# Attention parts in two partition halves, dummy products in waits, and values in four parts

## The chip, the cores and the metric

The kernel runs as one program on the eight cores of a Trainium2 chip. Two cores share one of the four sequences: both read all 512 tokens of it, and in the last block each keeps the 256 that it owns. Nothing is exchanged between cores. The metric is the device time of the slowest core in microseconds.

## The reference

Four transformer blocks follow one another on x of 4 x 512 x 256 float32, each modulated by a condition vector. Block 0 has one attention head of 256; blocks 1 to 3 have 16 heads of 16. Cut to what the change touches:

```python
# block 1 (block 2 alike)
scores = jnp.einsum('bqgrh,bkgh->bgrqk', q, k) * (1.0 / np.sqrt(HD))
a = jax.nn.softmax(scores, axis=-1)
out = jnp.einsum('bgrqk,bkgh->bqgrh', a, v).reshape(b, n, d)
...
# block 3
scores = jnp.einsum('bqhd,bkhd->bhqk', q, k) / np.sqrt(hd).astype(np.float32)
scores = scores - torus_dist[:, None, :, :] * torus_scale[None, :, None, None]
scores = jnp.where(pad, NEG_INF, scores)
attn = jax.nn.softmax(scores, axis=-1)
```

Each block ends with a projection, a second norm and an MLP of 1024.

## The kernel before

Each engine has its own program, written out by hand, and semaphores tie them together. Tokens go through in two chunks of 256 (`c`), weights and activations are split into a rounded high and a low part, and a product is three products of these.

**The ring.** A head has 16 values. For a score, q and k are each laid in three parts of 16 partitions: `KR = 3 * HD = 48` partitions hold q as (high, high, low) and k as (high, low, high). `stage` has them with all heads side by side, and `load_k` and `load_q` (lines 348 to 356) move each part, for 16 heads, into `k_ring` and `q_ring`: six DMAs of 256 KB a chunk, in pieces of 1 KB. The other 80 partitions of both rings are there as well: the q ring is cleared by GpSimd (line 524) and the k ring gets selector rows, from a copy in DRAM (`sel_scr`, lines 327 and 374). Four of them, from partition 64 on (`SHIFT`), pick for each head the shift that stands in the same rows of `q_ring`. All score products contract over 128 partitions.

**Attention of blocks 1 and 2.** 64 units a block: a *peak* product (`peak`, lines 697 to 716) gives scores of 128 queries, whose maxima DVE takes (`peak_max`); they are turned (`turn_shift`), copied by ScalarE (`keep_shift`) and spread by SyncE into the shift rows (`spread_shift`, line 362), one DMA for each group of 8 units. Then the scores are computed again with keys on the partitions (`turned_scores`, line 755), with the shift in them, ScalarE takes the exponential, and `values` (line 768) multiplies by v, four heads in four groups of 32 columns. `attention` runs `STEPS` = 64 + 8 + 4 steps; step s has peak 12 + s, turned scores of unit s - 8 and, every second time, values of unit s - 12. The first 12 peaks, `early_peaks`, stand ahead of the steps, partly before the projections of the second chunk. So steps 0 to 7 (the lead) have peaks only, 8 to 51 both, and 52 to 75 no peaks. Peaks rotate over three PSUM banks (`PK`), turned scores over two (`TS`).

**The last block** (`attention3`) has scores with 512 columns (`scores3`, line 853), a distance bias added and reduced on DVE (`max3`), the exponential (`exp3`), a transpose on TensorE (`turn3`, line 861) and copies on ScalarE and DVE (`copy3`). When the 8 units of a group are done, `values3` issues its 16 products in one burst (line 880). A mask row is one more row of the k ring.

**Dummies.** `keep_warm` (line 581) issues products of ones into a bank that is not in use; a product of float32 shows as two instructions. `WARM` has their numbers by place; there are 6 before the first early peak of blocks 1 and 2.

## Time and profile before

| | us |
|---|---|
| median of 3 runs | 475.43 |
| lowest, highest | 473.62, 476.56 |
| the profiled execution | 475.69 |
| its span, slowest core (4) | 473.9 |
| spans of the other cores | 468.0 to 473.6 |
| PE, DVE, ACT, POOL busy | 381.5, 272.1, 217.9, 156.4 |

The span runs from the first to the last instruction of the slowest core. PE is TensorE, DVE VectorE, ACT ScalarE, POOL GpSimd, SPq the queue of SyncE. Products overlap, so the busy time of PE is the union of their spans and not a sum. `128*128` is rows by columns of the array that a product uses.

### The profile page before, as it was taken

The numbers are of one execution on the slowest core, as the hardware profiler recorded it, in microseconds if no ns is written. First come the engines' busy times: TensorE is split into PE (matmuls) and PEld (weight loads), VectorE is DVE, ScalarE is ACT, GpSimd is POOL, SyncE is SP. The second block draws the span as 40 slices with busy tenths as digits, with TensorE's granted clock in tenths as the row PEclk, the third lists the DMA queues.
The fourth block names the chain that finished last, engine by engine and source line by source line (L and its number), as shares of the span: only waits on it lengthen the run. The fifth ranks groups of instructions, "written<-read, shape, count | busy, mean of one in ns | idle before, by whom it ended". The sixth has DMA issues, their size and how long they took to land. (4 is left out here: it accounts for less than half of the span.)

```text
span 473.9 us, 7388 instructions; the slowest of 8 cores (468.0 to 473.9 us)
## 1 busy us (share of the span) xinstructions
PE 381.5 (81%) x2758; PEld 303.2 (64%) x2758; DVE 272.1 (57%) x611; ACT 217.9 (46%) x464; POOL 156.4 (33%) x240
## 2 busy tenths in 40 slices
PE   7789869956589999998938589999999807877767
PEld 6678558855466666587938466665688705545466
DVE  1842695535467766446526667775266606988342
ACT  3374321510136566744603156558645205967333
POOL 0893593000026501913011048106450105655010
PEclk9799995996759999999968589999999965979999
DMA  7996000891863400000471942200000697000000
GB/s 202 325 313 185 0 1 0 190 143 23 100 125 106 143 3 3 3 12 0 53 83 30 104 137 90 71 3 6 1 9 1 75 117 230 2 1 0 1 0 24
DMA packets 14223, 34.55 MB, mean 73 GB/s; under 512 B 1626, under 2 KB 10459, under 8 KB 12444
## 3 DMA queue, kind: packets, MB, share of 16 engines
q1 hardware_dynamic: 13372, 33.29, 32.6%
q10 hardware_dynamic: 816, 0.79, 1.6%
q8 instruction: 22, 0.36, 0.3%
q14 instruction: 13, 0.11, 0.1%
HBM read 24.90 MB, written 0.95 MB: 55 GB/s over the span
## 5 line engine op out<-in xcount | busy, mean ns | idle before, releaser
L1090 ACT ACTIVATE probsT<-ps 128x512 f32<-128x512 f32 x128 | 70.0, 594 | 38.4 <-PE ps L755 37.5
L428 POOL TENSOR_TENSOR rstd<-veps,neg_half 128x2 f32<-128x2 f32 x15 | 10.5, 700 | 165.8 <-DVE veps L1319 142.0
L1429 DVE TENSOR_REDUCE neg_part<-ps 128x2 f32<-128x512 f32 x64 | 41.2, 685 | 36.3 <-PE ps L708 36.3
L755 PE MATMUL ps<-q_ring,k_ring 128*128 128x256 f32 x256 | 53.5, 301 | 4.3 <-DMA q_ring<-shift 3.6
L708 PE MATMUL ps<-k_ring,q_ring 128*128 128x256 f32 x128 | 32.6, 387 | 29.7 <-issue 17.4
L1436 DVE TENSOR_REDUCE neg_max<-ps 128x1 f32<-128x512 f32 x64 | 42.6, 686 | 19.7 <-PE ps L716 19.7
L755 PEld LDWEIGHTS ps<-q_ring,k_ring 128*128 128x128 f32 x256 | 45.0, 199 | 11.9 <-ACT probsT L1090 4.6
L1151 ACT ACTIVATE hid_hi<-ps,vec 128x256 fp32r<-128x256 f32 x56 | 26.5, 474 | 50.0 <-PE ps L923 50.0
L708 PEld LDWEIGHTS ps<-k_ring,q_ring 128*128 128x128 f32 x128 | 25.7, 268 | 35.7 <-issue 18.4
L458 POOL TENSOR_TENSOR w_lo<-w,w_hi 128x256 fp32r<-128x256 f32 x64 | 47.4, 772 | 0.0
L1030 ACT ACTIVATE h_hi<-hf 128x256 fp32r<-128x256 f32 x30 | 12.5, 418 | 62.1 <-DVE hf L1339 61.6
L768 PE MATMUL ps<-probsT,v_aug 128*32 128x256 f32 x512 | 40.5, 391 | 0.7 <-ACT shift L1083 0.7
L1558 DVE TENSOR_TENSOR hid_lo<-ps,hid_hi 128x256 fp32r<-128x256 f32 x56 | 23.4, 422 | 30.1 <-ACT ps L1152 30.1
L923 PE MATMUL ps<-h_hi,w_hi 128*128 128x256 f32 x112 | 34.9, 311 | 7.0 <-DVE hid_lo L1558 6.2
L934 PE MATMUL ps<-w_hi,hid_hi 128*128 128x256 f32 x112 | 33.0, 295 | 2.6 <-DVE hid_lo L1558 2.6
L1119 ACT ACTIVATE probs<-probs,neg_max 128x512 f32<-128x512 f32 x32 | 23.1, 722 | 25.0 <-DVE neg_max L1509 25.0
L1509 DVE CUSTOM_DVE_ANT_0 probs<-dist_h,ps 128x512 f32<-128x512 f32 x32 | 21.3, 675 | 20.8 <-PE ps L853 20.8
L934 PE MATMUL ps<-w_lo,hid_hi 128*128 128x256 f32 x112 | 32.3, 289 | 0.0
L934 PE MATMUL ps<-w_hi,hid_lo 128*128 128x256 f32 x112 | 32.3, 288 | 0.0
L923 PE MATMUL ps<-h_lo,w_hi 128*128 128x256 f32 x112 | 32.1, 287 | 0.0
L923 PE MATMUL ps<-h_hi,w_lo 128*128 128x256 f32 x112 | 32.1, 287 | 0.0
L853 PE MATMUL ps<-k_ring,q_ring 128*128 128x512 f32 x32 | 17.3, 554 | 15.8 <-DMA k_ring<-stage 14.6
(160 smaller groups left out, 977.1 us busy)
## 6 DMA issues: line engine op xcount, KB each, us to landing
w<-in_w SPq DMA_DIRECT2D x8, 1024.0 KB, 10.2
k_ring<-stage SPq DMA_DIRECT2D x18, 256.0 KB, 7.0
ada_rest<-in_ada_w SPq DMA_DIRECT2D x1, 3584.0 KB, 30.2
w_qkv<-in_wqkv SPq DMA_DIRECT2D x4, 768.0 KB, 7.6
q_ring<-stage SPq DMA_DIRECT2D x12, 256.0 KB, 11.4
k_ring<-sel_rows SPq DMA_DIRECT2D x1, 2560.0 KB
w_o<-in_wo SPq DMA_DIRECT2D x3, 512.0 KB, 3.6
rows<-in_rows SPq DMA_DIRECT2D x1, 1152.0 KB, 16.3
```

The costliest lines, as they stand in the source:

```text
L458: last = TT(lp, wp, hp, ALU.subtract)
L708: last = mm(ps[:, bank, NC * j:NC * (j + 1)], q_ring[:, 0, i, P * qt:P * (qt + 1)], k_ring[:, i, toks(half)], start=True, stop=True)
L755: last = mm(ps[:, TS[u % 2], NC * j:NC * (j + 1)], k_ring[:, i, P * kt:P * (kt + 1)], q_ring[:, c, i, :], start=True, stop=True)
L768: last = mm(ps[Q4 * j:Q4 * (j + 1), OB, 0:NC], v_aug[:, kt, gg % G * GH + j, :], probsT[:, (u + j // 2) % PT, NC * (j % 2):NC * (j % 2 + 1 ...
L923: last = mm(ps[:, PK[f % 2], 0:NC], w[:, t, P * f:P * (f + 1)], a[:, c, t, :], start=(k == 0), stop=(k == len(terms) - 1))
L934: last = mm(ps[:, MLP_BANK[c], D * i:D * (i + 1)], a[:, f % RING, tok], w[:, f, :], start=(f == 0 and k == 0 and i == 0), stop=(f == FT - ...
L1090: A(probsT[:, u % PT, :], ps[:, TS[u % 2], :], ACT.Exp).then_inc(S["exp_done"], 1)
L1119: A(probs3[:, u % P3, :], probs3[:, u % P3, :], ACT.Exp, bias=neg_max3[:, u:u + 1], scale=-1.0, accum_out=den3[:, u % CT, u // CT:u // CT ...
L1151: A(hid_hi[:, f % RING, :], ps[:, PK[f % 2], 0:NC], GELU[l], bias=b)
L1429: V.tensor_reduce(neg_part[:, half, g, qt, 2 * pair:2 * (pair + 1)], ps[:, bank, :].rearrange("p (j n) -> p j n", j=2), AX.X, ALU.max, neg ...
L1436: V.tensor_reduce(neg_max[:, gg, qt, j:j + 1], ps[:, bank, :], AX.X, ALU.max, negate=True).then_inc(S["max_done"], 1)
L1558: TT(hid_lo[:, f % RING, :], ps[:, PK[f % 2], 0:NC], hid_hi[:, f % RING, :], ALU.subtract).then_inc(S["hid_split"], 1)
```

## The change

The rings have two halves: partitions 0 to 47 hold the parts of heads 0, 2, 4, ..., partitions 64 to 111 those of heads 1, 3, 5, .... Each half has one more row, 48 or 112: ones in `k_ring`, the shift of each head in `q_ring` (in the last block the mask in `k_ring` and ones in `q_ring`). Peaks contract over 48 partitions and turned scores over 49, peaks and turned scores alternate between the halves in opposite phase, and the order of heads in a group follows. The selector rows, the zero rows and the clearing are gone, every part load and every shift is two DMAs, `ada_rest` no longer lies in the q ring. Dummies: 38 and 30 instead of 6 before the first early peak of blocks 1 and 2, 15 before the wait for chunk 1's k parts, one in each step of the lead, 54 before the last block's wait for its parts. `values3` issues its 16 products as four parts in four steps; `LAG3N` and ScalarE's `take_out` follow.

```diff
 U = 2 * G * GU
 KR = 3 * HD
 SHIFT = 2 * Q4
+HALF_P = P // 2
+HS = H // 2
 MASK_BIG = 2.0 ** 100
 L = 4
...
 NORM_AT, QKV_AT = 3, 5
-WARM = (16, 8, 3, 6, 4, 4, 8, 5)
+WARM = (16, 8, 3, {1: 38, 2: 30}, 4, 4, 8, 5)
+WARM_SECOND = 15
+WARM_LAST = 54
+LAG3V = NT - 1
...
+LAG3N = 7
 LAG3T, LAG3E = 4, 2
...
             def load_k(l, c):
-                for r, part, ready in ((0, 0, "k_rounded"), (2, 0, "k_rounded"), (1, 1, "k_split")):
+                for n, part, ready in ((0, 0, "k_rounded"), (2, 0, "k_rounded"), (1, 1, "k_split")):
                     sp.wait_ge(S[ready], seq(l, c))
-                    sp.dma_start(k_ring[HD * r:HD * (r + 1), :, toks(c)].bitcast(F32), head_parts(2 + part, c)).then_inc(k_loaded[c], 16)
+                    for r in range(2):
+                        at = HALF_P * r + HD * n
+                        sp.dma_start(k_ring[at:at + HD, :, toks(c)].bitcast(F32), head_parts(2 + part, r, c)).then_inc(k_loaded[c], 16)
             def load_q(l, c):
-                for r, part, ready in ((0, 0, "q_rounded"), (1, 0, "q_rounded"), (2, 1, "q_split")):
+                for n, part, ready in ((0, 0, "q_rounded"), (1, 0, "q_rounded"), (2, 1, "q_split")):
                     sp.wait_ge(S[ready], seq(l, c))
-                    sp.dma_start(q_ring[HD * r:HD * (r + 1), c, :, :].bitcast(F32), head_parts(part, c)).then_inc(q_loaded[c], 16)
+                    for r in range(2):
+                        at = HALF_P * r + HD * n
+                        sp.dma_start(q_ring[at:at + HD, c, :, :].bitcast(F32), head_parts(part, r, c)).then_inc(q_loaded[c], 16)
             def spread_shift(l, gg):
                 sp.wait_ge(S["shift_kept"], group(l, gg))
                 c, g = gg // G, gg % G
-                sp.dma_start(q_ring[SHIFT:SHIFT + GH, c, GH * g:GH * (g + 1), :].bitcast(F32),
-                             shift[SHIFT:SHIFT + GH, :].bitcast(F32).unsqueeze(1).broadcast_to([GH, GH, NC])).then_inc(S["shift_set"], 16)
-            def zero_row(rows, n):
-                return sel_scr[0:1, 0:GH * NC].unsqueeze(1).broadcast_to([rows, n, GH * NC])
+                for r in range(2):
+                    at = HALF_P * r + KR
+                    sp.dma_start(q_ring[at:at + 1, c, 2 * g:2 * (g + 1), :].bitcast(F32),
+                                 shift[SHIFT + r:SHIFT + GH:2, :].bitcast(F32)).then_inc(S["shift_set"], 16)
             load_qkv(1)
             for l in range(1, L):
...
                     sp.wait_ge(S["gates_ready"], 1)
                     sp.wait_ge(S["sel_kept"], 16)
-                    sp.dma_start(k_ring[KR:P, :, :].bitcast(F32).rearrange("r (g j) n -> r g (j n)", g=G),
-                                 sel_scr[0:P - KR, :].unsqueeze(1).broadcast_to([P - KR, G, GH * N])).then_inc(S["sel_loaded"], 16)
-                    sp.wait_ge(S["q_cleared"], 1)
+                    for r in range(2):
+                        at = HALF_P * r + KR
+                        sp.dma_start(k_ring[at:at + 1, :, :].bitcast(F32), one_row.unsqueeze(1).broadcast_to([1, HS // GH, GH * N])).then_inc(S["sel_loaded"], 16)
                     sp.wait_ge(S["mask_formed"], 1)
                     sp.dma_start(mask_scr, mask_row[:]).then_inc(S["mask_stored"], 16)
-                else:
+                if l == LAST:
                     sp.wait_ge(S["proj_done"], seq(l - 1, 1))
-                    if l < LAST:
-                        sp.dma_start(q_ring[SHIFT:SHIFT + GH, :, :, :].bitcast(F32).rearrange("r c (g j) n -> r (c g) (j n)", g=G),
...
-                if l == LAST:
                     sp.wait_ge(S["mask_stored"], 16)
-                    sp.dma_start(k_ring[SHIFT:SHIFT + 1, :, :].bitcast(F32),
-                                 mask_scr.unsqueeze(1).broadcast_to([1, H, N])).then_inc(S["mask_loaded"], 16)
+                    for r in range(2):
+                        at = HALF_P * r + KR
+                        sp.dma_start(q_ring[at:at + 1, 0, :, :].bitcast(F32), one_row).then_inc(S["sel_loaded"], 16)
+                        sp.dma_start(k_ring[at:at + 1, :, :].bitcast(F32),
+                                     mask_scr.unsqueeze(1).broadcast_to([1, HS, N])).then_inc(S["mask_loaded"], 16)
                 load_k(l, 0)
                 if l < LAST:
                     load_q(l, 0)
...
             split_qkv(1, lambda: rsqrt(0, 1, 1))
             add_row(0, 1, 1)
-            pool.wait_ge(S["ada_summed"], 2)
-            nc.gpsimd.memset(q_ring[:].bitcast(F32), 0.0).then_inc(S["q_cleared"], 1)
             gate_rows()
...
-                    g, pair, qt = m // GM, m % GM // CT, m % CT
+                    g, r, qt = m // GM, m % 2, m % GM // 2
+                    rows_r = ring_rows(r, KR)
                     for j in range(2):
-                        i = GH * g + 2 * pair + j
-                        last = mm(ps[:, bank, NC * j:NC * (j + 1)], q_ring[:, 0, i, P * qt:P * (qt + 1)], k_ring[:, i, toks(half)],
+                        i = 2 * g + j
+                        last = mm(ps[:, bank, NC * j:NC * (j + 1)], q_ring[rows_r, 0, i, P * qt:P * (qt + 1)], k_ring[rows_r, i, toks(half)],
                                   start=True, stop=True)
...
                 last.then_inc(S["shift_turned"], 1)
             def turned_scores(l, u):
-                gg, kt, pair = u // GU, u % GU // 2, u % 2
-                c = gg // G
+                gg, kt, r = u // GU, u % GU // 2, (u + 1) % 2
+                c, rows_r = gg // G, ring_rows(r, KR + 1)
                 if u == 0:
-                    pe.wait_ge(q_loaded[1], 48 * l)
+                    pe.wait_ge(q_loaded[1], 96 * l)
+                    pe.wait_ge(S["sel_loaded"], 32)
                 if u % GU == 0:
-                    pe.wait_ge(S["shift_set"], 16 * group(l, gg))
+                    pe.wait_ge(S["shift_set"], 32 * group(l, gg))
                 if u >= 2:
                     pe.wait_ge(S["exp_done"], unit(l, u - 2))
                 for j in range(2):
-                    i = gg % G * GH + 2 * pair + j
-                    last = mm(ps[:, TS[u % 2], NC * j:NC * (j + 1)], k_ring[:, i, P * kt:P * (kt + 1)],
-                              q_ring[:, c, i, :], start=True, stop=True)
+                    i = gg % G * 2 + j
+                    last = mm(ps[:, TS[u % 2], NC * j:NC * (j + 1)], k_ring[rows_r, i, P * kt:P * (kt + 1)],
+                              q_ring[rows_r, c, i, :], start=True, stop=True)
                 last.then_inc(S["scores_ready"], 1)
...
                 early_peaks(l, EARLY - sum(EARLY_BEFORE))
-                pe.wait_ge(k_loaded[1], 48 * l)
                 pe.wait_ge(S["k_split"], seq(l, 1))
                 pe.wait_ge(S["q_split"], seq(l, 1))
                 pe.wait_ge(S["v_stored"], seq(l, 1))
+                keep_warm(TS[0], WARM_SECOND)
+                pe.wait_ge(k_loaded[1], 96 * l)
                 for s in range(STEPS):
+                    if s < LEAD:
+                        keep_warm(TS[0], 1)
                     if EARLY + s < U:
                         peak(l, EARLY + s)
                     u = s - LEAD
...
                 else:
                     pe.wait_ge(S["ev3_act"], copied(u, False))
-            def values3(g):
-                for u in range(GU * g + GU - 2, GU * g + GU):
-                    copy3(u)
-                pe.wait_ge(S["ev3_act"], copied(GU * g + GU - 1, False))
-                pe.wait_ge(S["ev3_dve"], copied(GU * g + GU - 1, True))
-                if g:
-                    pe.wait_ge(S["out_taken"], group(LAST, g - 1))
-                for k in range(NT):
-                    for j in range(GH):
-                        last = mm(ps[Q4 * j:Q4 * (j + 1), OB, 0:NC], v_aug[:, k, GH * g + j, :], probsT3[g % 2][:, j, k, :],
-                                  start=(k == 0), stop=(k == NT - 1))
-                last.then_inc(S["values_done"], 1)
+            def values3(g, k):
+                if k == 0:
+                    for u in range(GU * g + GU - 2, GU * g + GU):
+                        copy3(u)
+                    pe.wait_ge(S["ev3_act"], copied(GU * g + GU - 1, False))
+                    pe.wait_ge(S["ev3_dve"], copied(GU * g + GU - 1, True))
+                    if g:
+                        pe.wait_ge(S["out_taken"], group(LAST, g - 1))
+                for j in range(GH):
+                    last = mm(ps[Q4 * j:Q4 * (j + 1), OB, 0:NC], v_aug[:, k, GH * g + j, :], probsT3[g % 2][:, j, k, :],
+                              start=(k == 0), stop=(k == NT - 1))
+                if k == NT - 1:
+                    last.then_inc(S["values_done"], 1)
             def spread3(g):
...
                 pe.wait_ge(S["v_stored"], seq(LAST, 1))
-                for s in range(U3 + LAG3T + LAG3E + 2):
+                keep_warm(TS[0], WARM_LAST)
+                pe.wait_ge(k_loaded[0], 96 * LAST)
+                pe.wait_ge(k_loaded[1], 96 * LAST)
+                pe.wait_ge(q_loaded[0], 96 * LAST)
+                pe.wait_ge(S["mask_loaded"], 32)
+                pe.wait_ge(S["sel_loaded"], 64)
+                for s in range(U3 + LAG3T + LAG3E + 2 + LAG3V):
                     if s < U3:
                         scores3(s)
                     u = s - LAG3T
                     if 0 <= u < U3:
                         turn3(u)
                     u -= LAG3E + 1
-                    if u >= 0 and u % GU == GU - 1:
-                        values3(u // GU)
-                        if u >= GU:
-                            proj_part(LAST, u // GU - 1)
-                        spread3(u // GU)
+                    k = (u + 1) % GU
+                    if GU - 1 <= u < U3 + NT - 1 and k < NT:
+                        g = (u + 1) // GU - 1
+                        values3(g, k)
+                        if k == NT - 1:
+                            if g:
...
                     pe.wait_ge(S["k_split"], seq(l, 0))
-                    keep_warm(TS[0], WARM[3])
+                    keep_warm(TS[0], WARM[3][l])
                     early_peaks(l, EARLY_BEFORE[0])
...
-            def load_q3(part, rows, ready):
+            def load_q3(part, parts, ready):
                 act.wait_ge(S[ready], seq(LAST, 0))
-                for r in rows:
-                    act.dma_start(q_ring[HD * r:HD * (r + 1), 0, :, :].bitcast(F32), head_parts(part, 0)).then_inc(q_loaded[0], 16)
+                for n in parts:
+                    for r in range(2):
+                        at = HALF_P * r + HD * n
+                        act.dma_start(q_ring[at:at + HD, 0, :, :].bitcast(F32), head_parts(part, r, 0)).then_inc(q_loaded[0], 16)
             def exp0(i):
```

TensorE from the end of chunk 1's projections in block 1: the last early peaks and the lead. L708 are peak products, two a peak, L740 the turning of the shift, L755 turned scores. Before:

```order
L708 MATMUL ps<-k_ring,q_ring 128x256 x20
L740 MATMUL ps<-ident,neg_max 4x128 x2
L708 MATMUL ps<-k_ring,q_ring 128x256 x6
L755 MATMUL ps<-q_ring,k_ring 128x256 x2
```

The same place now; L586 are the dummies, L714 the peaks, L746 the turning, L762 the turned scores:

```order
L714 MATMUL ps<-k_ring,q_ring 128x256 x8
L586 MATMUL ps<-ones 128x128 x16
L714 MATMUL ps<-k_ring,q_ring 128x256 x2
L586 MATMUL ps<-ones 128x128
...
L746 MATMUL ps<-ident,neg_max 4x128 x2
L586 MATMUL ps<-ones 128x128
L714 MATMUL ps<-k_ring,q_ring 128x256 x2
L586 MATMUL ps<-ones 128x128
L714 MATMUL ps<-k_ring,q_ring 128x256 x4
L762 MATMUL ps<-q_ring,k_ring 128x256 x2
```

Peaks and turned scores keep their order; 15 dummies stand ahead of the wait, and one ahead of each of the lead's eight peaks (the first of them is the 16th).

TensorE in the last block's attention, at the end of the first group. L853 are scores, L861 transposes, L880 values, L890 the reciprocals. Before:

```order
L853 MATMUL ps<-k_ring,q_ring 128x512
L861 MATMUL ps<-ident,probs_74 128x128 x4
L880 MATMUL ps<-probsT_0_71,v_aug 32x256 x16
L890 MATMUL ps<-ident,rec_x 128x128 x2
L853 MATMUL ps<-k_ring,q_ring 128x512
```

And now, with L864, L872, L891 and L902 in their places:

```order
L891 MATMUL ps<-probsT_0_71,v_aug 32x256 x4
L864 MATMUL ps<-k_ring,q_ring 128x512
L872 MATMUL ps<-ident,probs_74 128x128 x4
L891 MATMUL ps<-probsT_0_71,v_aug 32x256 x4
L864 MATMUL ps<-k_ring,q_ring 128x512
L872 MATMUL ps<-ident,probs_74 128x128 x4
L891 MATMUL ps<-probsT_0_71,v_aug 32x256 x4
L864 MATMUL ps<-k_ring,q_ring 128x512
L872 MATMUL ps<-ident,probs_74 128x128 x4
L891 MATMUL ps<-probsT_0_71,v_aug 32x256 x4
L902 MATMUL ps<-ident,rec_x 128x128 x2
```

The scores and transposes of three units now stand between the four parts of the values, and the last part and the reciprocals come three steps later.

SyncE's queue at the start of block 1. Before:

```order
L374 DMA k_ring<-sel_rows 80x4x2048
L378 DMA mask_bias<-mask_row 1x512
L351 DMA k_ring<-stage 16x16x256 x3
L356 DMA q_ring<-stage 16x16x256 x3
```

Now (L388 the ones, L362 and L369 the parts):

```order
L388 DMA k_ring<-one_row 1x2x2048 x2
L390 DMA mask_bias<-mask_row 1x512
L362 DMA k_ring<-stage 16x8x256 x6
L369 DMA q_ring<-stage 16x8x256 x6
```

The load of 80 partitions is gone from ahead of the parts, and the parts are six issues instead of three.

## Rows read from the trace of the kernel before

**Rows 1.** The page, part 2: granted TensorE clock, 40 slices of 11.8 us, tenths.

```profile
PEclk9799995996759999999968589999999965979999
```

**Rows 2.** Windows by stage: length, busy us of each engine, clock, DMA share, GB/s.

```profile
core 4: us, PE busy (x) PEld busy (x) DVE busy (x) ACT busy (x) POOL busy (x), PEclk, DMA share, GB/s
101.40:137.10 35.70, 18.44 (x102) 16.26 (x102) 18.45 (x37) 3.69 (x6) 0.69 (x1) 0.70 0.71 97
137.10:183.45 46.35, 46.02 (x359) 31.88 (x359) 31.99 (x58) 27.59 (x53) 16.81 (x28) 0.94 0.21 69
...
379.60:393.75 14.15, 0.00 (x0) 0.03 (x1) 0.77 (x3) 0.09 (x1) 0.00 (x0) 0.57 1.12 129
393.75:441.36 47.61, 40.03 (x252) 26.15 (x253) 39.93 (x96) 34.73 (x86) 26.70 (x39) 0.81 0.11 47
```

**Rows 3.** Windows, same columns: eight steps with peaks, then eight without, block 1.

```profile
174.97:183.45 8.48, 8.48 (x70) 5.73 (x69) 6.20 (x12) 5.10 (x10) 0.00 (x0) 1.00 0.02 4
183.45:189.87 6.42, 6.07 (x57) 3.61 (x57) 3.02 (x11) 5.10 (x10) 2.37 (x4) 1.00 0.02 3
```

**Rows 4.** Timeline of TensorE, block 1: start us, us, instruction, in the full-clock steps.

```profile
143.99 0.39 PE L755 MATMUL ps<-q_ring,k_ring 128*128 128x256 f32 x2
...
144.46 0.40 PE L755 MATMUL ps<-q_ring,k_ring 128*128 128x256 f32 x2
144.79 0.64 PE L768 MATMUL ps<-probsT,v_aug 128*32 128x256 f32 x8
145.36 0.50 PE L708 MATMUL ps<-k_ring,q_ring 128*128 128x256 f32 x2
```

**Rows 5.** Windows, same columns, around the ring loads of block 1.

```profile
94.00:96.00 2.00, 2.00 (x19) 2.00 (x19) 1.14 (x4) 0.60 (x1) 0.00 (x0) 1.00 1.03 221
98.00:100.00 2.00, 2.00 (x18) 1.87 (x16) 0.42 (x1) 0.57 (x2) 0.00 (x0) 1.00 1.13 110
120.00:122.00 2.00, 2.00 (x20) 2.00 (x18) 1.18 (x2) 0.64 (x2) 0.00 (x0) 1.00 0.29 66
```

**Rows 6.** Timeline of TensorE: dummies, early peaks; in brackets idle before, and its releaser.

```profile
99.89 1.50 PE L581 MATMUL ps<-ones 128*128 128x128 f32 x12
110.76 1.62 PE L708 MATMUL ps<-k_ring,q_ring 128*128 128x256 f32 x6 [9.37 <-issue]
...
116.28 0.95 PE L708 MATMUL ps<-k_ring,q_ring 128*128 128x256 f32 x6
...
129.10 3.57 PE L708 MATMUL ps<-k_ring,q_ring 128*128 128x256 f32 x12 [4.87 <-DMA k_ring<-stage]
```

**Rows 7.** Timeline of SyncE's queue: start and length of the DMA issues, block 1.

```profile
93.34 2.00 SPq L351 DMA_DIRECT2D k_ring<-stage  x3
...
120.06 1.90 SPq L351 DMA_DIRECT2D k_ring<-stage  x3
...
134.13 0.75 SPq L362 DMA_DIRECT2D q_ring<-shift  x1
```

**Rows 8.** Timeline of TensorE: first turned scores to first values, low clock.

```profile
137.18 0.77 PE L755 MATMUL ps<-q_ring,k_ring 128*128 128x256 f32 x2 [1.91 <-DMA q_ring<-shift]
...
141.12 0.63 PE L755 MATMUL ps<-q_ring,k_ring 128*128 128x256 f32 x2
...
141.97 0.63 PE L755 MATMUL ps<-q_ring,k_ring 128*128 128x256 f32 x2
...
143.08 0.64 PE L768 MATMUL ps<-probsT,v_aug 128*32 128x256 f32 x8
```

**Rows 9.** Timeline of the last block's attention: bursts of values, DVE's gaps.

```profile
409.10 1.93 PE L880 MATMUL ps<-probsT,v_aug 128*32 128x256 f32 x32
...
422.09 3.64 PE L880 MATMUL ps<-probsT,v_aug 128*32 128x256 f32 x32
...
427.40 0.69 DVE L1509 CUSTOM_DVE_ANT_0 probs<-dist_h,ps 128x512 f32<-128x512 f32 x1 [3.04 <-PE ps L853]
...
441.36 0.69 DVE L1509 CUSTOM_DVE_ANT_0 probs<-dist_h,ps 128x512 f32<-128x512 f32 x1 [3.59 <-PE ps L853]
```

77 lines of the change are left out of this document (36 added, 41 removed).

## The prediction

> **What bounds the kernel now.** I read the busy time by stage first, then the granted clock, then the timelines of TensorE, VectorE and SyncE in the stages that have gaps. The profiled execution took 475.69 us, of which the span is 473.9; the other 1.8 us lie around it and are left alone. Both are within 0.3 us of the 475.43 median of the runs shown. A measurement of this kernel can tell about 1% (4.8 us) from no change.
>
> The stage table [rows 2] shows three kinds of stage. In the attention of block 1, 137.10 to 183.45, PE is busy 46.02 of 46.35 us, VectorE (DVE) 31.99 and ScalarE (ACT) 27.59: TensorE is the bound. One group of eight steps says the same: 8.48 of 8.48 us PE, 6.20 DVE, 5.10 ACT [rows 3]. Inside it one step's turned pair starts at 143.99 and the next one's at 144.46, so the two pairs of a step, peaks and turned scores, take 0.47 us, 0.235 each. Every second step has four values products in two passes, which start at 144.79; the next peak follows at 145.36, 0.57 us on [rows 4]. Block 2 has the same stage.
>
> The second kind is a wait for q and k parts that SyncE moves from the stage buffer into the ring. TensorE sits 9.37 us before the first early peak, 4.87 us before the first peak of the second chunk [rows 6], and 14.15 us before the last block's attention, where the DMA engines are at share 1.12 and move 129 GB/s [rows 2]. In all these waits nobody waits for an engine: the queue is full. The granted clock falls to 0.50 (1.2 GHz) in and behind the waits; over 101.40 to 137.10 it is 0.70, and the page's clock line dips at each of them [rows 1, 2].
>
> The third is the last block's attention, 393.75 to 441.36: 47.61 us with DVE 39.93, PE 40.03 and ACT 34.73 [rows 2]. DVE runs nearly without gaps except for 3.04 and 3.59 us [rows 9], each behind one burst of 16 values products that took 3.64 us at the low clock and 1.93 us at the high one.
>
> **The change, part by part.**
>
> *Bytes of the ring.* The 80-row selector load (2560 KB) and the zero-row loads go. SyncE issued the first part of chunk 0 at 93.34 [rows 7]. The stretch 94 to 96 still moved 221 GB/s (selector rows from DRAM) and 98 to 100 moved 110 GB/s, the rate of ring parts [rows 5], so the parts began between 96 and 98, at 97. In chunk 1 the issue was at 120.06 [rows 7] and the engines were busy 0.29 of 120 to 122 [rows 5]: with an empty queue they begin 1.4 us behind the issue, which would have been 94.7. The parts stood 2.3 us behind the selector rows. The dummies ahead of the wait grow from 6 to 38: 12 instructions took 1.50 us, 0.11 each after the first 0.28 [rows 6], so 76 take 8.6 from 99.89 and end at 108.5. The wait ended at 110.76 [rows 6]; the landing (110.76 - 2.3) and the dummies both come out at 108.5. **Gain 2.3 us**; 0 if the rate falls by as much, and no more than 2.3 because the dummies stand there. Block 2 has no selector load in front: 0. The 15 dummies in chunk 1's wait take 3.6 us, under its 4.87.
>
> *Twice as many part loads.* The bytes are the same and a part is 128 KB. Three issues took 2.00 us [rows 7], 0.67 each; at 129 GB/s a 128 KB part needs 1.0 us, so issue stays ahead of the transfers, and ScalarE's three extra issues in the last block (2 us of its queue) stand before work whose result joins a queue that is full until the wait ends. Cost 0; if issue did bound, 12 x 0.67 = 8.0 us is still less than the 12 us that 1.5 MB take. The shift row now has two issues. SyncE needed 0.75 us for one [rows 7], so each group's shift lands some 0.7 us later. In block 1 the first one stands behind the load of dist anyway; in the steady groups five steps of some 0.9 us cover it; in the last two groups of a block it costs up to 0.65 us each. While TensorE waits for it, the next peaks stand behind it, and DVE and ACT behind those.
>
> *The clock behind the waits.* Six early peak products took 1.62 us at 0.50 and 0.95 us at full clock [rows 6]. The stretch behind them has five early peaks, four transposes and twelve dummies before the clock is up again, while DVE's maxima cover most of it: **0.8 us a block, 1.6 us**. From the first turned pair to the first values, 137.18 to 143.08 is 5.90 us in block 1 [rows 8], five steps; with the clock up and the pairs side by side, five of ACT's exponentials at 0.6 us and the shift's copy and waits are what is left, some 3.8 us. That is 2.1 us; for block 2, where the clock rises earlier, I take 1.2: **3.3 us**. The first turned pair itself doesn't come earlier than the ring parts and dist let the shift land. The 54 dummies ahead of the last wait end at about 391.8, under the 393.75 at which it ended [rows 2]. The single dummies of the lead steps, 0.22 us each, lie under DVE's 0.69.
>
> *Row halves.* Peaks read 48 and turned scores 49 partitions, from 0 or from 64, and a peak and the turned pair behind it always lie in opposite halves and in different banks. Nothing in this trace runs two products in two row halves. The nearest row is that of the values, four products in four column groups: two passes at a pair's time would be 2 x 0.235 = 0.47 us and they take 0.57 [rows 4], so the four run together at 1.2 times the time of one. Bounds for a step's two pairs are 0.235 (one covers the other) and 0.47 (no overlap); I take 0.28 = 0.235 x 1.2, the nearest row's factor. The switch between forms is in the same rows: the values start 0.33 us after a turned pair that otherwise takes 0.235, so 0.10 us. Scores to values and back switched before too; the shift, denominator and projection products of a group now switch as well, 3 x 0.10. A group of eight steps becomes 8.5 - 8 x 0.19 + 0.3 = 7.3 us, above DVE's 6.2. The saving of 1.2 us on five groups in each of two blocks is **12.0 us** (bounds: -3.0, if nothing overlaps and the switches cost; +16 with full overlap, a group of 6.9).
>
> The Trainium skill (TensorE: Matmul & The Clock Gate, section Part 3: Packing small matmuls) gives 3.07 times the rate for four row tiles of 32 rows; read as 77% for two, a step would be an estimated 0.30 us and the sum 1.6 us smaller. No row of this trace shows row tiles. The skill's page TensorEngine Tiling (Array Packing), Key Properties, says that changing the tiling mode drains the engine, which speaks against this change; the trace's 0.10 us at each entry into the values agrees that there is a price and says how large it is.
>
> *Tail of each block* (24 steps without peaks): two turned pairs of two steps overlap, 12 x 0.19 = 2.3 us, less the two late shifts, 1.3 us. ACT has 5.10 of 6.42 us there [rows 3] and takes some of it: 0.7 a block, **1.4 us**; bounds -2.6 and +4.6.
>
> *Last block's values in four parts.* The scores can now run between the parts, so DVE's gaps of 3.04 and 3.59 us should go, and a part costs 0.48 us warm (1.93 / 4). Against it: scores now take 49 rows and stand between 128-row transposes, 64 more switches of 0.10 us, 6.4 us of PE time where PE has 7.6 us free. I take **5.0 us** out of DVE's 7.7 us of idle time [rows 2, 9]; bounds 0 and 7.7. After it, the chain's tail is the same: the last group's four parts have nothing between them.
>
> *At no cost:* the clearing of the q ring on GpSimd goes; GpSimd waits after it for the gates either way. The copy of the selector rows in DRAM shrinks, but what waits for it, chunk 0's parts, is issued when k is rounded (93.34), long after the start's loads. Maxima have the same sizes, only other columns.
>
> Sum: 2.3 + 1.6 + 3.3 + 12.0 + 1.4 + 5.0 = 25.6. 473.9 - 25.6 = 448.3, plus 1.8 is **450 us**.
>
> **Rivals.**
> 1. *Weight loads come one at a time.* Each product has a weight load of 128 columns, and a load with its product takes 0.235 / 2 = 0.117 us in the pairs [rows 4]. If loads of the two halves wait for each other, a step with three loads takes 0.35 us, not 0.28: 8 x 0.07 = 0.56 us a group, 10 groups: **456 us**. For it: rows can't tell load from product as the bound, both would give 0.117. Against it: the values' four loads fit in beside their products.
> 2. *The halves don't overlap at all.* The 12.0 us go, 3.0 us of switches come, tail and lead lose 2: **467 us**. For it: no row shows the form.
> 3. *Switches fill TensorE in the last block*: its 5.0 us go, **455 us**. For it: TensorE already has 40 of 47.61 us.
> 4. *The clock falls inside the attention stages, slower than before.* The pairs now leave TensorE idle or half-filled in steps where DVE is late, and the clock fell in the last block, where PE was 84% busy (0.81, [rows 2]), but not in the groups of block 1 (1.00, [rows 3]). At 0.50 a serial step takes 0.85 us (141.12 to 141.97, [rows 8]), a paired one 0.51, four values parts 4 x (0.89 + 0.24), the rest twice 1.7: 12.0 us a group instead of 7.3. All ten groups would cost 47 us: 497 us. It decides from 55% of the groups on (25.6 / 47 = 0.54); with three quarters of them at the low clock it is **485 us**. Against it: PE would still be near 7 us busy in a group of 7.3.
>
> **How the numbers follow.** Forecast 0.52 (450 us); weight loads 0.18 (456); no overlap 0.13 (467); last block without gain 0.10 (455); clock 0.07 (485). The forecast's own range is 441 to 457: below, groups at 6.9 us (-4), the last block at 7.7 (-2.7) and a better lead and tail (-2); above, a lost lead term and rival 3. The range of 441 to 466 reaches nearly to the case without overlap. The 1% bounds are 470.7 and 480.2: the first four cases lie below 470.7, no overlap by so little that I move 0.04 of it, so faster 0.89, same 0.04, slower 0.07.
>
> **What would show it.** A group of eight steps at 7.3 us and PE rows of 64-row form starting together (0.56 us for two steps' pairs), against 7.9 (rival 1) or 8.8 (rival 2). First early peak at about 108.5 and clock 1.00 from there to the tail; with 0.50 rows in mid-attention rival 4 holds. Last block's attention 42 to 43 us with no DVE gap over 1 us. The forecast is wrong if the groups stay above 8.2 us, or if the ring parts land later than before.

## The result, and the profile after

The changed kernel is slower: 487.57 us (median of four runs, 483.46 to 490.05) beside 476.0 for the kernel before (473.62 to 477.09), a ratio of 1.0242 with a 95% interval of 1.0149 to 1.0334, so 1.5 to 3.3% slower. Ratios in this text leave out executions in which the cores of one half of the chip ran clearly slower at a lower clock; medians take in all. The forecast was 450 us, with a range of 441 to 466. The profiled execution of the changed kernel took 483.46 us, with a span of 481.7.

To find where the time went I cut each core's execution at the moments at which SyncE issues the first k part of a chunk, and at the store of the output. The timeline of SyncE's queue gives these moments, here for core 3 of the changed kernel (start us, us, issue):

```profile
82.10 3.80 SPq L362 DMA_DIRECT2D k_ring<-stage  x6
105.72 3.69 SPq L362 DMA_DIRECT2D k_ring<-stage  x6
...
366.90 11.85 SPq L362 DMA_DIRECT2D k_ring<-stage  x12
479.21 0.34 SPq L422 DMA_DIRECT2D out_x<-x  x1
```

The same cut on all eight cores of every run gives this table. Each entry is the median of the eight cores, in us. "Start" ends at the first k part of block 1; the "projections" of a block reach from chunk 0's k to chunk 1's k; "attention" goes on from there to the next block's first k, so that it holds the MLP too; "last" reaches from the last block's first k to the store.

| run | start | proj. 1 | attention 1 | proj. 2 | attention 2 | last |
|---|---|---|---|---|---|---|
| before | 91.4 | 26.5 | 112.0 | 26.2 | 113.8 | 99.1 |
| changed | 83.1 | 23.6 | 113.7 | 24.7 | 118.2 | 112.3 |
| e5_dma_clear | 84.1 | 27.1 | 112.7 | 26.2 | 114.1 | 99.0 |
| e6_four_parts | 93.3 | 25.8 | 114.5 | 26.1 | 113.8 | 95.4 |
| e2_once | 83.0 | 23.6 | 114.9 | 24.1 | 120.6 | 106.4 |
| e4_full_array | 84.2 | 23.6 | 116.3 | 24.1 | 120.3 | 125.5 |
| e8_no_last_dummies | 83.5 | 23.6 | 115.3 | 23.9 | 120.1 | 112.4 |
| e7_same_half | 83.8 | 23.6 | 114.6 | 26.0 | 117.8 | 112.3 |
| e9_clear_four | 84.1 | 26.4 | 110.9 | 26.1 | 114.1 | 95.5 |
| e10_plus_waits | 83.8 | 27.0 | 111.3 | 25.9 | 113.9 | 96.0 |

The change gains 8.3 us at the start, where the prediction had nothing, 2.9 and 1.5 us in the projections, and loses 1.7 and 4.4 us in the attention of blocks 1 and 2 and 13.2 us in the last block. These six differences are: -8.3 - 2.9 + 1.7 - 1.5 + 4.4 + 13.2 = +6.6 us. The two profiled spans differ by 7.8; the medians of the timed runs by 11.6, so the timed runs of the changed kernel, of which the profiled one was the fastest, lost some 5 us more than this cut shows; where, no trace tells.

**The start.** In the kernel before, VectorE's parameter steps, operations on 128x2 elements, stood still while GpSimd cleared the q ring. Timeline of VectorE and GpSimd, core 3 of the kernel before:

```profile
61.31 7.50 DVE L1268 TENSOR_SCALAR par<-ada 128x2 f32<-128x2 f32 x1
61.86 6.96 DVE L1269 COPY par<-ada 128x2 f32<-128x2 f32 x1
...
62.29 6.56 DVE L1276 SCALAR_TENSOR_TENSOR par<-ada,vec 128x2 f32<-128x2 f32 x1
68.83 0.16 DVE L1277 SCALAR_TENSOR_TENSOR par<-ada,vec 128x2 f32<-128x2 f32 x1
...
61.86 6.92 POOL L524 MEMSET q_ring<- 128x8192 f32 x1
```

The same steps in the changed kernel, core 3, where no clearing runs:

```profile
59.61 0.64 DVE L1286 TENSOR_SCALAR par<-ada 128x2 f32<-128x2 f32 x1
60.16 0.15 DVE L1287 COPY par<-ada 128x2 f32<-128x2 f32 x1
...
60.58 0.15 DVE L1294 SCALAR_TENSOR_TENSOR par<-ada,vec 128x2 f32<-128x2 f32 x1
```

Eight steps that take 0.15 us (the first 0.64) in the changed kernel all ended at 68.8 us, when the clearing did. From the first of the eight to the step behind them it is 68.83 - 61.31 = 7.52 us; without the clearing it is 1.04 (59.61 to 60.65), so the stall is 6.5 us. The first step itself already comes 1.7 us earlier on this core (59.61 for 61.31), which has another cause. The reader should note that VectorE counts as busy in the first fence: a busy share does not show such a stall, only a duration far from that of the same operation elsewhere does.

**A group of eight steps.** In the changed kernel (windows, core 3; columns as in [rows 2]), for the 8.48 us of [rows 3]:

```profile
157.70:166.15 8.45, 7.37 (x72) 4.20 (x68) 5.89 (x12) 5.10 (x12) 0.00 (x0) 1.00 0.00 0
```

TensorE's busy time fell from 8.48 to 7.37 us, yet the group takes 8.45. The timeline of TensorE in that group says why:

```profile
158.23 0.49 PE L722 MATMUL ps<-k_ring,q_ring 48*128 48x512 f32 x1
158.23 0.61 PE L762 MATMUL ps<-q_ring,k_ring 49*128 49x256 f32 x3
...
159.32 0.64 PE L775 MATMUL ps<-probsT,v_aug 128*32 128x256 f32 x8 [0.37 <-ACT shift L1101]
159.89 0.44 PE L787 MATMUL ps<-ident,va 128*128 128x128 f32 x2
160.26 0.50 PE L722 MATMUL ps<-k_ring,q_ring 48*128 48x512 f32 x1
160.26 0.62 PE L762 MATMUL ps<-q_ring,k_ring 49*128 49x256 f32 x3
...
160.94 0.64 PE L775 MATMUL ps<-probsT,v_aug 128*32 128x256 f32 x8
161.99 0.44 PE L794 MATMUL ps<-ident,rec_x 128*128 128x128 f32 x2 [0.41 <-DVE rec_x L1469]
...
163.96 1.13 PE L822 MATMUL ps<-w_o,va 128*128 128x256 f32 x4 [0.31 <-DVE va L1481]
165.02 0.49 PE L722 MATMUL ps<-k_ring,q_ring 48*128 48x512 f32 x1
```

A peak and the turned pair behind it start together (158.23 and 158.23, 160.26 and 160.26), so the row halves do run side by side. From 160.26 to the values at 160.94, two steps' pairs and the switch to the values take 0.68 us, against 1.11 in the kernel before (176.87 to 177.98, core 4). But the brackets are new: 0.37, 0.41 and 0.31, together 1.09 us in the group, in which TensorE waits in order for ScalarE's shift copy and for two of VectorE's results. In the kernel before TensorE reached these points so late that the results were there, if only just (core 4: reciprocals copied at 178.51, their product at 178.57); a group there was 8.48 of 8.48 busy. What VectorE did ahead of the second wait:

```profile
160.80 0.69 DVE L1455 TENSOR_REDUCE neg_max<-ps 128x1 f32<-128x512 f32 x1 [0.75 <-PE ps L722]
161.41 0.20 DVE L1467 RECIPROCAL rec<-ps 128x8 f32<-128x8 f32 x1
161.64 0.29 DVE L1469 COPY rec_x<-rec 128x256 f32<-128x256 f32 x1
```

The turned denominators are out at 159.89 + 0.44 = 160.33, but in VectorE's own order the maximum of the next peak stands ahead of the reciprocals, and TensorE issues that peak at 160.26. VectorE sits idle for 0.75 us, takes the maximum, and only then the reciprocals, for which TensorE waits until 161.99. So peak, maximum, reciprocals and the product that turns them form a chain, and TensorE's shorter pairs do not shorten it. The normed values at 163.96 hang on such a chain too.

And each 128-row product between 64-row ones has become dearer: 0.37 us from the turned denominators to the next peak (0.19 in the kernel before, 176.68 to 176.87 on core 4), 0.36 from the turned reciprocals (0.20), 1.06 from the projection's part (0.78). That is 0.62 us a group more. The fourth and fifth groups of both blocks, all at full clock, take 8.45 to 8.49 us on all eight cores in both kernels; the sums come out alike, the parts do not.

**The clock.** Page of the changed kernel, the granted clock in 40 slices:

```profile
PEclk9999999998577999999969589999999985556999
```

and the windows of its last block, core 3:

```profile
388.80:393.36 4.56, 3.23 (x15) 1.66 (x14) 4.04 (x11) 2.38 (x7) 1.73 (x3) 1.00 0.91 377
394.00:400.00 6.00, 5.39 (x16) 2.99 (x15) 5.36 (x12) 4.98 (x15) 4.53 (x7) 0.50 0.01 3
400.00:406.00 6.00, 6.00 (x19) 3.66 (x19) 3.74 (x9) 4.12 (x11) 3.35 (x5) 0.50 0.00 0
...
412.00:418.00 6.00, 6.00 (x30) 2.76 (x28) 3.19 (x8) 2.11 (x5) 0.00 (x0) 0.50 0.01 3
...
436.00:442.00 6.00, 6.00 (x25) 3.45 (x24) 1.39 (x5) 1.68 (x5) 5.11 (x9) 0.57 0.00 0
```

The dummies before the wait hold the clock at 1.00, the scores start at it, and then it falls to 0.50 (1.2 GHz) and stays there for 41 to 48 us on every core, although from 400 on TensorE counts as busy in every microsecond. VectorE, which had 39.93 of 47.61 us in [rows 2] and set the pace, is busy 3.4 us in six on average from 400 to 442: TensorE at half clock has taken its place. The lead of block 1 shows the same on a smaller scale (windows, core 3):

```profile
105.72:114.72 9.00, 7.51 (x60) 6.73 (x59) 4.53 (x8) 0.60 (x1) 0.00 (x0) 1.00 0.94 125
114.72:123.72 9.00, 9.00 (x32) 5.97 (x32) 4.67 (x8) 1.66 (x2) 0.00 (x0) 0.62 0.69 110
123.72:132.72 9.00, 9.00 (x56) 5.49 (x55) 6.34 (x12) 4.72 (x9) 2.79 (x4) 0.50 0.51 167
132.72:141.72 9.00, 7.92 (x70) 4.35 (x66) 5.91 (x10) 5.10 (x10) 7.60 (x16) 0.74 0.10 20
```

### The profile page after: what moved, and what is told of

The parts are those of the page before. It is cut to its first block, busy times and chain, and to the rows that moved or that the text cites. A ratio compares the mean times of both kernels' runs of the same rounds, so it can differ in the third digit from the quotient of the medians.

```text
span 481.7 us, 8058 instructions; the slowest of 8 cores (475.4 to 481.7 us)
## 1 busy us (share of the span) xinstructions
PE 429.4 (89%) x3070; PEld 320.2 (66%) x3070; DVE 265.7 (55%) x611; ACT 217.6 (45%) x464; POOL 147.6 (31%) x239
## 4 chain that ended last, share of the span: by engine, by line
PE 68%; DVE 14%; issue 7%; ACT 5%; DMA 3%; SPq 1%; ACTq 1%; POOL 0%; DVEq 0%; POOLq 0%
PE ps L586 9%; PE ps L775 7%; PE ps L950 6%; PE ps L872 6%; PE ps L939 5%; PE ps L762 5%; PE ps L714 4%; PE ps L864 4%; PE ps L634 3%; PE ps L822 3%; PE ps L891 3%; PE ps L722 2%; DVE neg_max L1455 2%; PE ps L809 2%; DMA w_qkv<-in_wqkv 2%
## 5 line engine op out<-in xcount | busy, mean ns | idle before, releaser
L586 PE MATMUL ps<-ones 128*128 128x128 f32 x454 | 62.0, 292 | 3.6 <-DVE v_aug L1400 1.6
L586 PEld LDWEIGHTS ps<-ones 128*128 128x128 f32 x454 | 56.6, 202 | 8.2 <-issue 2.6
L762 PE MATMUL ps<-q_ring,k_ring 49*128 49x256 f32 x256 | 53.1, 347 | 0.0
L775 PE MATMUL ps<-probsT,v_aug 128*32 128x256 f32 x512 | 44.5, 425 | 3.6 <-ACT shift L1101 3.6
L1169 ACT ACTIVATE hid_hi<-ps,vec 128x256 fp32r<-128x256 f32 x56 | 26.5, 474 | 43.5 <-PE ps L939 43.5
L762 PEld LDWEIGHTS ps<-q_ring,k_ring 49*128 49x128 f32 x256 | 36.1, 214 | 7.1 <-ACT probsT L1108 4.9
L714 PE MATMUL ps<-k_ring,q_ring 48*128 48x256 f32 x128 | 30.4, 394 | 4.9 <-DVE neg_part L1447 3.4
L714 PEld LDWEIGHTS ps<-k_ring,q_ring 48*128 48x128 f32 x128 | 21.6, 255 | 14.8 <-DVE neg_part L1447 8.7
```

What stands on the lines that cost most here:

```text
L586: mm(ps[:, bank, 0:P], ones[:], ones[:], start=True, stop=True)
L714: last = mm(ps[:, bank, NC * j:NC * (j + 1)], q_ring[rows_r, 0, i, P * qt:P * (qt + 1)], k_ring[rows_r, i, toks(half)], start=True, stop=True)
L762: last = mm(ps[:, TS[u % 2], NC * j:NC * (j + 1)], k_ring[rows_r, i, P * kt:P * (kt + 1)], q_ring[rows_r, c, i, :], start=True, stop=True)
L775: last = mm(ps[Q4 * j:Q4 * (j + 1), OB, 0:NC], v_aug[:, kt, gg % G * GH + j, :], probsT[:, (u + 1 - j % 2) % PT, NC * (j // 2):NC * (j // ...
L1169: A(hid_hi[:, f % RING, :], ps[:, PK[f % 2], 0:NC], GELU[l], bias=b)
```

## The experiments

Eight kernels ran. The first four shared the runs of the kernel before on one chip (median 482.25 us, 13 runs), the last four those on another (476.6, seven runs). A time is best read as a ratio to these, and a stage by the table above, where eight cores stand for each entry.

**1. The clearing alone (e5_dma_clear).** From the kernel before:

```diff
             load_qkv(1)
+            sp.wait_ge(S["ada_summed"], 2)
+            sp.wait_ge(S["sel_kept"], 16)
+            sp.dma_start(q_ring[KR:P, :, :, :].bitcast(F32).rearrange("r c (g j) n -> r (c g) (j n)", g=G),
+                         zero_row(P - KR, 2 * G)).then_inc(S["q_cleared"], 16)
...
-            pool.wait_ge(S["ada_summed"], 2)
-            nc.gpsimd.memset(q_ring[:].bitcast(F32), 0.0).then_inc(S["q_cleared"], 1)
```

> The kernel before, with one thing changed: rows 48 to 127 of the q ring are cleared by one transfer of 2.6 MB from rows of zeros, issued by SyncE once the second conditioning sum is done (about 62 us, where no transfer runs), and GpSimd's clearing of 128x8192 elements (6.92 us) is gone. Theory A, that this clearing held up VectorE's parameter steps and with them block 1: VectorE's parameter steps take 0.15 us each in place of 6.5 to 7.5, block 1's first k part is issued 7 to 8 us earlier, and the whole is 468 us for 476. Rival B, that the clearing cost nothing and the changed kernel's earlier start comes from its other edits: 476, within 1%.

Measured: 473.27 us beside 482.25, ratio 0.9795 (0.9591 to 0.9999, so only just clear of 1; experiment 7 repeats it). The start takes 84.1 us for 91.4 and all later stages are those of before within 0.8 us. The parameter steps take 0.15 us each (60.69, core 6). Theory A holds, and B falls: 7.3 of the changed kernel's 8.3 us at the start come with the clearing gone.

**2. The four parts alone (e6_four_parts).** The kernel before with the changed kernel's `values3(g, k)`, its loop and its lags (LAG3V = 3, LAG3N = 7); nothing else.

> The kernel before, with only the last block's values done in four parts of four products, one behind each unit's transposes (the lags as in the changed kernel); scores keep 128 rows, no dummy products are added. Theory A, that the values in four parts and their switches make the last block 13 us longer: 486 to 489 us for 476. Rival B, that they bring what was predicted for them: 471. Rival C, that they change little, and the last block's loss comes from scores over 49 rows or from the dummy products ahead of them: 474 to 479, with a granted clock in the last block of 0.8 or more, as before.

Measured: ratio 1.0005 (0.9931 to 1.0079), which is rival C by the whole time. The last block alone says more: 95.3 to 95.5 us on all eight cores, for 97.2 to 100.4 before, so 3.7 us less in the median; in this profiled run the start and attention 1 were longer, 1.9 and 2.5 us, in stages that the edit does not touch. The granted clock is 1.00 once it has risen (windows, core 3 of this run):

```profile
396.00:402.00 6.00, 5.88 (x26) 4.54 (x24) 6.00 (x17) 5.52 (x16) 5.91 (x9) 0.61 0.31 131
402.00:408.00 6.00, 4.88 (x30) 3.31 (x29) 6.00 (x15) 6.00 (x17) 4.07 (x7) 1.00 0.01 3
...
432.00:438.00 6.00, 4.52 (x44) 2.60 (x42) 3.04 (x10) 4.17 (x10) 0.00 (x0) 1.00 0.00 0
```

So the four parts are not what made the last block longer. With scores over 128 rows they are worth most of what the prediction gave them.

**3. The changed kernel without the four parts (e2_once).** LAG3V = 0, LAG3N = 4, and the old loop with all 16 products in one burst.

> The changed kernel, with the last block's values back in one burst of 16 products for each group (and the old lags); scores over 49 rows and all dummy products stay. Theory A (the four parts cause the loss): last block back to 99 us from its first k part's issue to the store, the whole 474 to 476 us. Rival C (the 49 rows or the dummies cause it): the clock in the last block still falls to 0.50 some 5 us after the first score, and the whole stays at 483 to 490.

Measured: 488.18 us (480.1 to 491.68), no difference from the changed kernel that these runs can tell. Last block 106.4 us: 5.9 less than with the parts, 7.3 more than before. The clock falls to 0.50 some 5 us into the scores here too, but for 17 to 21 us in place of 41 to 48; it then comes back to 1.00 and on every core falls once more, for 3 to 7 us, towards the end. Rival C is right on the fall. But the parts are not neutral here: with 49-row scores they go with a longer stretch at the low clock and 5.9 us more, with 128-row scores (experiment 2) they gain 3.7.

**4. More work for the whole array (e4_full_array).** In the last block's `turn3`, behind its waits:

```diff
+                keep_warm(TS[u % 2], 1)
                 for k in range(NT):
                     last = turn(ps[:, TS[u % 2], P * k:P * (k + 1)], probs3[:, u % P3, P * k:P * (k + 1)], ident[:])
```

> The changed kernel, with one more dummy product of 128 rows and 128 columns ahead of the transposes of each of the last block's 32 units, into the bank that the transposes then overwrite. Theory A, that the clock falls there because too little of the array works: the granted clock stays near 1.00 in the last block, a unit takes 1.0 to 1.2 us in place of 1.8, and the whole is 470 to 476 us. Rival B, that the clock falls for another reason: 0.50 as before, each dummy costs 0.1 us more at that level, and the whole is 486 to 494.

Measured: 506.16 us (500.24 to 509.69). Seven cores were at 0.50 from some 5 us into the scores until some 7 us before the last one, 58 us each, and took 125.5 to 125.7 us for the last block. One, core 6, stayed at 1.00 and took 100.5. The windows of core 3, then the same of core 6:

```profile
404.00:410.00 6.00, 6.00 (x20) 3.69 (x18) 2.36 (x6) 3.30 (x8) 3.28 (x5) 0.50 0.00 0
...
404.00:410.00 6.00, 6.00 (x44) 3.56 (x43) 5.97 (x14) 4.65 (x12) 3.77 (x6) 1.00 0.02 4
```

Both theories missed, B by the price alone. A single 128-row product in each unit does not hold the clock on seven cores of eight, and at the low clock it costs far more than the 0.1 us that I gave it. Timeline of core 3:

```profile
404.59 0.79 PE L864 MATMUL ps<-k_ring,q_ring 49*128 49x512 f32 x1
...
406.89 0.79 PE L864 MATMUL ps<-k_ring,q_ring 49*128 49x512 f32 x1
```

A unit takes 2.30 us, against 1.77 in the changed kernel (401.08 to 402.84 there), so 0.53 us for each dummy. What the run shows best was not planned: the same program, on cores of one chip, is 25 us longer at 0.50 than at 1.00. That is more than the whole of the last block's loss. Even at 1.00 it is, with its dummies, 5 us above the 95.4 of experiment 2.

**5. The changed kernel without the last dummies (e8_no_last_dummies).** WARM_LAST = 0.

> The changed kernel without the 54 dummy products ahead of the last block's scores; the rest stays. Theory A, that scores over 49 rows (with everything else of the last block as it is) do not bring the clock up: the last block starts at 0.50 and stays there for most of its attention, and takes 112 us or more from its first k part's issue to the store (112.3 with the dummies, 100.4 in the kernel before); the whole 488 or more. Rival B, that the dummy products bring the fall on (the clock is spent ahead of the scores and falls 5 us into them): without them the clock rises to 1.00 after some 8 us, as in the kernel before, the last block takes 95 to 98 us and the whole 470 to 474.

Measured: 488.36 us, ratio 1.0242 (1.0181 to 1.0303), last block 112.4. Without them the scores start at 0.50, at 385.24, and on seven cores the clock stays there for 45 us or more (the first of them to rise, core 7, takes 109.1); on core 5 it rises some 26 us in, and the last block takes 102.6. Theory A's numbers come out. On the last block's time the 54 dummies have no effect.

This run also allows the closest comparison with 128-row scores. Its last block differs from that of experiment 2 in the rows of the scores and in the halved part loads, which have landed by then; parts, lags, transposes and values are alike, and no dummies stand ahead in either. TensorE at 0.50, core 3, experiment 2 first:

```profile
396.85 0.78 PE L854 MATMUL ps<-k_ring,q_ring 128*128 128x512 f32 x1
397.42 1.05 PE L862 MATMUL ps<-ident,probs 128*128 128x128 f32 x4
398.13 0.78 PE L854 MATMUL ps<-k_ring,q_ring 128*128 128x512 f32 x1
```

and here:

```profile
393.36 0.79 PE L864 MATMUL ps<-k_ring,q_ring 49*128 49x512 f32 x1
394.09 1.11 PE L872 MATMUL ps<-ident,probs 128*128 128x128 f32 x4
395.13 0.79 PE L864 MATMUL ps<-k_ring,q_ring 49*128 49x512 f32 x1
```

One score and four transposes take 398.13 - 396.85 = 1.28 us with 128 rows and 395.13 - 393.36 = 1.77 us with 49. That is 0.49 us for two changes of form, 0.24 each on average, with no wait in either stretch; 0.16 of it lies between the score and the transposes, 0.33 between the transposes and the next score. At full clock, again on core 3, experiment 2 first and then the changed kernel:

```profile
401.73 0.47 PE L854 MATMUL ps<-k_ring,q_ring 128*128 128x512 f32 x1
402.13 0.63 PE L862 MATMUL ps<-ident,probs 128*128 128x128 f32 x4
402.51 0.47 PE L854 MATMUL ps<-k_ring,q_ring 128*128 128x512 f32 x1
```

```profile
391.34 0.50 PE L864 MATMUL ps<-k_ring,q_ring 49*128 49x512 f32 x1 [0.78 <-DVE neg_max L1528]
391.77 0.66 PE L872 MATMUL ps<-ident,probs 128*128 128x128 f32 x4
392.36 0.49 PE L864 MATMUL ps<-k_ring,q_ring 49*128 49x512 f32 x1
```

The unit takes 402.51 - 401.73 = 0.78 us and 392.36 - 391.34 = 1.02, so 0.12 for each change on average. The Trainium skill (TensorEngine Tiling (Array Packing), Key Properties) says that a change of tiling mode drains the engine; the rows agree that a change has a price.

**6. Peaks and turned scores on the same rows (e7_same_half).** In `peak` and in VectorE's maxima, `r = 1 - m % 2` and `r = 1 - e % 2` in place of `m % 2` and `e % 2`.

> The changed kernel, with the order of the two row halves swapped in the peak products alone, so that a step's peaks and turned scores lie on the same 64 rows and cannot run beside each other. Theory A, that the overlap of the halves saves what the trace shows where TensorE sets the pace (0.68 us for two steps' pairs in place of 0.93): blocks 1 and 2 lose up to 0.13 us in each of 112 steps, 8 to 15 us in all, and the time goes to 496 to 502. Rival B, that engines waited for in order hide it: within 2 us of the changed kernel, 486 to 490.

Measured: 489.13 us, ratio 1.0275 (1.0207 to 1.0344), every stage within 1.3 us of the changed kernel. That is rival B by the number, but the edit did not do what I meant. Timeline of TensorE, core 3 of this run:

```profile
161.03 0.51 PE L722 MATMUL ps<-k_ring,q_ring 48*128 48x512 f32 x2
161.37 0.40 PE L762 MATMUL ps<-q_ring,k_ring 49*128 49x256 f32 x4
161.71 0.64 PE L775 MATMUL ps<-probsT,v_aug 128*32 128x256 f32 x8
```

Two peaks of two neighbouring steps end within 0.51 us, and four turned products within 0.40: a step's pair is now on one half, but the next step's pair is on the other and runs beside it. Two steps take 161.71 - 161.03 = 0.68 us, as in the changed kernel. So this run tells nothing of what the overlap is worth, only that it doesn't matter which of the neighbours it is with.

**7. Both gains on 128 rows (e9_clear_four).** Experiments 1 and 2 in one kernel.

> The kernel before with two edits: the q ring cleared by a transfer in place of GpSimd's clearing, and the last block's values in four parts. If the two gains add (first part 8 us earlier; last block 95.4 us for 97.4 to 100.4, at a granted clock of 1.00): 463 to 466 us where the kernel before takes 476, a ratio of 0.973 to 0.978. Rival, that the clock takes one of them back: 0.985 or more.

Measured: 466.72 us (463.99 to 488.59), ratio 0.9783 (0.9729 to 0.9838). Start 84.1, last block 95.5: both gains are there, and this version beats both kernels, by 10 us and, by the two ratios (0.9783 and 1.0242), by some 20.

**8. The dummies in the waits, on 128 rows (e10_plus_waits).** Experiment 7 and the changed kernel's dummies ahead of the first peaks and of the second half's k; none of its other new ones.

```diff
-WARM = (16, 8, 3, 6, 4, 4, 8, 5)
+WARM = (16, 8, 3, {1: 38, 2: 30}, 4, 4, 8, 5)
+WARM_SECOND = 15
```

> The same two edits, and the changed kernel's dummy products ahead of the first peaks of blocks 1 and 2 (38 and 30 for 6) and in the wait for the second half's k (15), none in the leads or the last block; the rings keep 128 rows. If the dummies are worth by themselves what the changed kernel shows there (23.6 us between the first and the second half's k issue, for 25.4 to 27.1; 24.6 for 26.2 in block 2): 4 us less than the version without them, 459 to 462. Rival, that dummies ahead of attention make the clock fall inside it: the 111 to 114 us that follow get as much longer, and the time is that of the version without them or more.

Measured: 466.01 us, ratio 0.9781 (0.9739 to 0.9824), that of experiment 7. The granted clock rises from 0.922 to 0.940 (mean over a core's span) to 0.948 to 0.965, and no stage gets shorter: 27.0 and 25.9 us in the projections, 111.3 and 113.9 in attention. The first theory is refuted. The 23.6 us that the changed kernel shows in block 1's projections is not the dummies' doing; what is left for it is the 2560 KB of selector rows, gone from ahead of the parts, and the parts themselves, which are loaded in halves; no run tried either alone.

## Why the prediction was wrong, by its own steps

*At no cost: the clearing.* Wrong by 7.3 us, in the kernel's favour. I asked whether GpSimd's next work waited for the clearing and not what it did to another engine; the eight durations of 6.5 to 7.5 us on VectorE stood in the trace. Shown by experiment 1. The Trainium skill (Trainium Architecture — The Big Picture, What this means for kernel authors) says that VectorE and GpSimd share a port pair, held by one of them at a time and not split. These rows agree: eight small steps held until GpSimd's instruction ended. By that rule I would have put the 6.92 us into the sum.

*Bytes of the ring: -2.3.* Held by the number. From the part's issue to the first early peak it took 97.23 - 82.10 = 15.1 us on core 3, against 110.76 - 93.34 = 17.4 [rows 6, 7]. But what ended last was not the load:

```profile
88.66 8.65 PE L586 MATMUL ps<-ones 128*128 128x128 f32 x76
97.23 0.74 PE L714 MATMUL ps<-k_ring,q_ring 48*128 48x256 f32 x6
```

The peaks start where the 38 dummies end, with no wait between. So the parts had landed before 97.23, their gain is more than 2.3 us, and the dummies took the rest of it, as the prediction's own cap said they could.

*Twice as many part loads: 0.* Held: the last block's scores start 388.78 - 366.90 = 21.9 us behind the first issue, against 22.6 before [rows 2] (393.75 less the 371.12 of that core's issue). Here too dummies ended last; without them (experiment 5, core 3) it is 385.24 - 364.10 = 21.1 us.

*The clock behind the waits: -1.6 and -3.3.* Missed. The waits themselves are warm now (1.00 in 105.72:114.72), but the clock falls in the lead, where I had taken it to be up for good. From the first turned scores of the first group to those of the second it is 8.0 us for 8.6 in block 1 (medians of the eight cores), and to those of the third 9.7 for 8.4: the cold stretch has moved, and grown. Experiment 8 adds that clock won in these waits is worth nothing on 128 rows either; why was not traced.

*Row halves: -12.0.* The step that failed is "a group of eight steps becomes 7.3 us". TensorE's part was right, 7.37 us busy for the 7.3 predicted. Two errors in it nearly cancel: two steps' pairs save 0.43 us for the 0.38 forecast, four times a group, and the switches around a group's 128-row products cost 0.62 for 0.30. But I set VectorE's and ScalarE's busy sums (6.2 and 5.1) against it and left out their latencies. The order's lags are counted in steps; steps whose pairs are shorter by a quarter bring TensorE to the shift, the reciprocals and the normed values before they are ready, and 1.09 us of in-order waits stand where 1.1 us of work went. Groups at full clock gained 0.03 us. With the cold stretch in the lead, the two attention stages lost 1.7 and 4.4 us. That longer lags, or the reciprocals ahead of the maximum in VectorE's order, would bring the gain back follows from this reading, and was not tried.

*Tail of each block: -1.4.* Missed. The last three groups, from the first turned scores of the sixth to the last ones, take 19.5 us in each block against 19.3 before (medians of the eight cores): +0.2 us a block in place of -0.7. TensorE is busy 6.87 of 6.87 us in the seventh group, where the kernel before took 6.5; what makes it longer was not separated.

*Last block: -5.0.* Two edits went into this sum, and they have opposite signs. The parts alone are worth 3.7 us (experiment 2). The 49-row scores are the failure. I priced their 64 switches at 0.10 us; they cost 0.12 at full clock and 0.24 at half (experiment 5). Worse, in this form the clock falls or fails to rise, and 112 us come out for 99. Rival 3 had the place, and rival 4 the mechanism; rival 4's own sentence that the groups of blocks 1 and 2 would run at the low clock did not come true, for most of them are at 1.00. Its price was sought in the wrong stage. The chance I gave the slower side was 0.07.

What is shown of the clock: the fall comes without the four parts as well (experiment 3), though they go with a longer stretch at the low clock; without the dummies ahead of it the clock is low from the start (experiment 5); and 128-row scores with the same parts run at 1.00 on all eight cores once the clock has risen (experiment 2). What stays open is which property of the 49-row form does it, the rows it leaves idle or the drains between forms, which TensorE's busy time counts as work; the run that would have had 128-row rings and scores over 48 of their rows was not made. Nor does the form fix the outcome: core 6 in experiment 4 held 1.00 through the whole last block, core 5 in experiment 5 came back to it, and in one timed run of the changed kernel core 4 took 467.4 us at a mean clock of 0.942 where the other seven took 478 to 484 at 0.89 to 0.91.

## What to carry to other kernels

Before taking an instruction off an engine at no cost, look for other engines' operations that last many times their usual duration beside it; "busy" hides such a stall. When a fixed order of instructions is tuned with lags counted in steps, making the steps shorter can move the time into waits: compare the round trip of each result, and what stands ahead of it in the other engine's order, with the new step, not the engines' busy sums. And products over part of the rows, mixed with full-height ones, pay for each change of form and can leave the clock at its low level, so price them for both levels.

## What was not expected of the hardware

- TensorE at 0.50 for more than 40 us while busy 6.00 of 6.00 us in window after window (changed kernel, 400 to 436). The Trainium skill (TensorE: Matmul & The Clock Gate, Part 1: The HAM clock gate) says that the throttled state is the default and that activity releases it. In these windows the clock did not come up at 6.00 of 6.00 us busy; the measurement decides, and a busy share in the profile is no sign that the clock will rise.
- Two levels for one program on one chip: 100.5 us at 1.00 and 125.5 at 0.50 for the last block (experiment 4).
- A clearing of 128x8192 elements on GpSimd (6.92 us) that held eight VectorE operations on 128x2 elements each for up to 7.50 us.
- A change between 49-row and 128-row products: 0.12 us on average at full clock and 0.24 at half.
